# Sturm sweeps on eight Trainium2 cores: the matrices of segments 1 to 3 are built by GpSimd instead of VectorE

## The chip, the cores and the metric

The kernel runs on the 8 cores of one Trainium2 chip. Each core takes 8 of the 64 graphs of the batch, and all cores compute the same eigenvectors of the same 128x128 matrix for themselves. No core talks to another. The metric is the device time of the slowest core in microseconds, from one launch.

A core has five engines that run side by side and meet at semaphores: TensorE (PE, its weight loads PEld), VectorE (DVE), ScalarE (ACT), GpSimd (POOL) and SyncE (SP, which issues the DMAs).

## The reference, cut

Four graph layers with a residual and a layer norm each. The change touches only the part of the second layer that finds the eigenvalues of the normalised Laplacian of `adj`:

```python
def _L1_gnn_ref(features, A, W1, b1, W2, b2):
    deg = jnp.sum(A, axis=0) + jnp.sum(A, axis=1) - jnp.diagonal(A)
    d_inv_sqrt = jnp.where(deg > 0, jax.lax.rsqrt(deg), 0.0)
    L = jnp.diag(deg) - A
    L_norm = d_inv_sqrt[:, None] * L * d_inv_sqrt[None, :]
    _, U = jnp.linalg.eigh(L_norm)
    agg = jnp.einsum('mn,bnd->bmd', U.T, features)
    h = jax.nn.relu(agg @ W1 + b1)
    return jnp.einsum('nm,bmd->bnd', U, h @ W2 + b2)

x = _layernorm(x + _L0_gnn_ref(x, adj, ...))   # graph convolutions, then windowed LSTMs
x = _layernorm(x + _L1_gnn_ref(x, adj, ...))
x = _layernorm(x + _L2_gnn_ref(x, ..., adj, ...))
x = _layernorm(x + _L3_gnn_ref(x, adj, ...))   # attention
```

## The kernel before

The eigenproblem is solved in stages. A Householder loop (NSTEP = 126 steps) brings the matrix to tridiagonal form, with diagonal D and off-diagonals E. Three Sturm sweeps then bracket all 128 eigenvalues at once: each of the 128 partitions looks for its own eigenvalue and tries PTS = 8 shifts at a time. A twisted factorisation and a refinement give the eigenvectors, and the rest of the four layers follows.

**A sweep.** For every shift the kernel runs a recurrence of polynomials along the diagonal, from both ends at once (the index `d` of size 2), 64 levels each way. Two levels are taken together as a 2x2 matrix, so there are 32 matrices, cut into `SEGS` = 4 segments of `PAIRS` = 8. The matrices stand in the tile `G`, which lies in the memory of `wnat`, so the trace calls it wnat. Of a matrix, element [0, 0] doesn't depend on the shift and is written once: for segment 0 by VectorE, for segments 1 to 3 by ScalarE (`levels_spread`). The rest depends on the shift, and `build(s_, i)` writes it for a whole segment with five VectorE operations of 128 elements per partition:

- i = 0: even diagonal minus shift, into `G[:, seg, 0, 1]`
- i = 1: odd diagonal minus shift, into the helper tile `odd_diff`
- i = 2: the product of the two, into `G[:, seg, 1, 1]`
- i = 3: the odd difference times the even off-diagonal, into `G[:, seg, 1, 0]`
- i = 4: the odd off-diagonal added to `G[:, seg, 1, 1]`

**The order on VectorE** is written out by hand. Segment 0 is built ahead of the sweep. Then, for each matrix, the chain does one multiplication (`terms`, L1139) and one addition (`polys`, L1144), each of which waits for the one before it. The function `between(slot)` puts something independent in behind each of these 16 operations of a segment: in slots 0 to 3 of segment s the builds 0 to 3 of segment s + 1, in slot 15 its build 4, in slots 8 to 10 the rescaling, and in listed slots steps of the sign counts (`counts`) and of the LSTM of the first layer (`lstm`). The LSTM steps wait for gates from ScalarE (`gate_read`), which in turn waits for TensorE. At the seam of two segments the last two polynomials are rescaled (L1103), a count product follows (L1062), and the next segment's first `terms` reads the new matrices.

**Shifts.** They are written ahead of each sweep, by L970 for the first and L1204 for the other two, from the result of the sweep before.

**GpSimd** takes a square root in every Householder step (L471), with four selections behind the first four, and then has nothing until `z2_done`, behind the sweeps (L482).

Of the kernel before, what the change touches and what calls it, by code (L numbers as in the profile page):

```python
# [16 lines left out]
ALU = mybir.AluOpType  # L17
# [4 lines left out]
N = 128  # L22
# [4 lines left out]
PTS = 8  # L27
# [25 lines left out]
def build(nc, x, adj, Wg0, bg0, Wg1, bg1, Wih, Whh, bih, bhh, W1, b1, W2, b2, W3, b3, Wqkv, Wo, out):  # L53
# [3 lines left out]
    with ExitStack() as ctx:  # L57
# [48 lines left out]
        scl, mags = sbuf("scl", [N, 2 * PTS]), sbuf("mags", [N, 2, 2 * PTS])  # L106
        odd_diff = [sbuf(f"odd_diff{i}", [N, SEG // 2, 2, PTS]) for i in range(2)]
        cnt = sbuf("cnt", [N, PTS])
        cmpb = sbuf("cmpb", [N, N, PTS])
        changes = sbuf("changes", [N, SEG + 1, PTS])  # L110

# [68 lines left out]
        z2_done, root_done, twist_reached = sem("z2_done"), sem("root_done"), sem("twist_reached")  # L180
        twist_chain, sweep_chain, narrow = sem("twist_chain"), sem("sweep_chain"), sem("narrow")
        levels_set, levels_spread = sem("levels_set"), sem("levels_spread")
        width_set, diagonal_set = sem("width_set"), sem("diagonal_set")
        cmp_ready, cmp_summed, cmp_read = sem("cmp_ready"), sem("cmp_summed"), sem("cmp_read")
        lam_in, lam_out, vec_signed, vt_ready, eig_done = (sem(n) for n in
# [244 lines left out]
        def _(pool):  # L430
# [38 lines left out]
            for k in range(NSTEP):  # L469
                pool.wait_ge(sumsq_done, k + 1)  # L470
                pool.tensor_tensor(norm2[:, :], sumsq4[:, :], half_col[:, :], ALU.pow).then_inc(norm_done, 1)  # L471
                if k < 4:
                    select(k)


            def root(i, L):

# [320 lines left out]
        def _(v):  # L798
            n = [0]

            def step(ins):

                n[0] += 1
                ins.then_inc(e_vec, 1)
                v.wait_ge(e_vec, n[0])
# [161 lines left out]

            v.memset(es[:, 2:3], FIRST_STEP)
            step(v.tensor_scalar(es[:, 3:4], iota_p[:, :], WIDTH / N, es[:, 0:1], ALU.mult, ALU.add))
            step(v.tensor_scalar(shifts[:, :], steps_f[:, :], FIRST_STEP, es[:, 3:4], ALU.mult, ALU.add))  # L970

# [54 lines left out]
                def end(self):  # L1028
                    v.sem_clear(range(self.sem.num, self.sem.num + 1))

            def sweep(lstm_slots, count_slots):
                link = Link(sweep_chain)
                marks = {}

# [64 lines left out]
                for s_ in range(SEGS):  # L1099
                    P = polys[:, s_, :, :]  # L1100
                    if s_ > 0:
                        link.need(marks["state"])
                        marks["state"] = link.mark(v.tensor_tensor(  # L1103
                            P[:, 0:2, :], polys[:, s_ - 1, SEG:SEG + 2, :],
                            scl[:, :].unsqueeze(1).broadcast_to([N, 2, 2 * PTS]), ALU.mult))
                        neighbours(s_ - 1, 0)
                        if s_ == 1:
                            v.wait_ge(levels_spread, 1)
                        link.need(marks["state"])
                    else:  # L1110
                        link.need(marks[s_, 4])

                    def between(slot):

                        if slot in count_slots[s_]:
                            next(counts)
                        if s_ == SEGS - 1:
                            pass
                        elif slot < 4:
                            build(s_ + 1, slot)  # L1120
                        elif slot == PAIRS:
                            marks["mags"] = link.mark(v.scalar_tensor_tensor(
                                mags[:, :, :], P[:, PAIRS:PAIRS + 2, :], -1.0, P[:, PAIRS:PAIRS + 2, :], ALU.mult, ALU.max))
                        elif slot == PAIRS + 1:
                            link.need(marks["mags"])
                            marks["mag"] = link.mark(v.scalar_tensor_tensor(
                                mags[:, 0, :], mags[:, 0, :], TINY, mags[:, 1, :], ALU.max, ALU.max))
                        elif slot == PAIRS + 2:
                            link.need(marks["mag"])
                            marks["scale"] = link.mark(v.reciprocal(scl[:, :], mags[:, 0, :]))  # L1130
                        elif slot == SEG - 1:
                            build(s_ + 1, 4)
                        if slot in lstm_slots[s_]:
                            next(lstm)

                    for i in range(PAIRS):
                        if i > 0:
# [35 lines left out]
            v.wait_ge(wt_done, 8)  # L1173
            step(v.tensor_copy(G[:, 0:PAIRS, 0, 0, :, :], spread_n(slice(0, PAIRS))))
            v.wait_ge(diagonal_set, 2)
            link = sweep(((12,), (4, 5, 11), (4, 5, 11, 12), (7, 8, 9, 10, 11, 12, 13, 14)),
                         ((), (6, 7, 13), (6, 7, 13), (1, 2, 3, 13, 15)))


# [16 lines left out]
            step(v.scalar_tensor_tensor(es[:, 0:1], es[:, 4:5], FIRST_STEP, es[:, 0:1], ALU.mult, ALU.add))  # L1196

            EARLY, LATE = (4, 5, 6, 7), (11, 12, 13, 14)
            for slots, count_slots in (
                    ((LATE, EARLY, EARLY + LATE, (7, 8, 13, 14)), ((), (11, 12, 13), (), (0, 1, 2, 3, 4, 5, 10, 12))),  # L1200
                    ((EARLY + LATE, LATE, EARLY, (4, 5, 6, 7, 9, 10, 12, 14)), ((), (5, 6, 7), (11, 12, 13), (0, 1, 2, 11, 13)))):
                link = Link(narrow)
                link(v.tensor_scalar(es[:, 2:3], es[:, 2:3], 1.0 / (PTS + 1), None, ALU.mult))
                link(v.tensor_scalar(shifts[:, :], steps_f[:, :], es[:, 2:3], es[:, 0:1], ALU.mult, ALU.add))  # L1204
                inner = sweep(slots, count_slots)
                link(v.tensor_scalar(cnt[:, :], cnt[:, :], iota_p[:, :], None, ALU.is_le, ALU.add, accum_out=es[:, 4:5]))
                link(v.scalar_tensor_tensor(es[:, 0:1], es[:, 4:5], es[:, 2:3], es[:, 0:1], ALU.mult, ALU.add))
                inner.end()
                link.end()
# [497 lines left out]
```

## Time and profile before

| | us |
|---|---|
| median of 3 runs | 441.29 (441.20 to 441.33) |
| profiled execution, its own time | 440.55 |
| its span on the slowest core (core 3) | 438.8 |
| spans of the eight cores | 437.8 to 438.8 |
| Householder loop and what leads up to it | 0 to about 281 |
| the three sweeps with their shifts | about 286 to 366 |
| eigenvectors and the rest of the layers | 366 to 438.8 |

The profile is of one execution. Between its span and its time lie 1.75 us, in which no instruction of a core is recorded. In the timeline a row gives an instruction's start, its recorded duration, engine, line, operation, and output and input tiles. The recorded duration holds the latency of the instruction, so neighbours on one engine overlap in it: what an instruction costs its engine is read from one start to the next.

### The profile page before, as it was taken

What the parts mean: (1) busy time and instruction counts of PE and PEld (TensorE: products, weight loads), DVE (VectorE), ACT (ScalarE), POOL (GpSimd) and SP (SyncE); (2) the same over time, 40 slices, a digit from 0 to 9 for tenths busy, and PEclk for the clock granted to TensorE, in tenths of its full rate; (3) what the DMA queues carried; (4) which work ended last, traced back from release to release, by engine and by line L of the source; (5) the groups of instructions that cost most, each with busy time, mean ns of one, the idle gap of its engine ahead of it and who ended that gap; (6) DMA issues with size and microseconds to landing.
All of it is one profiled execution on the core that took longest, in us unless ns stands there. A gap on an engine that the chain in (4) does not pass through costs nothing.

```text
span 438.8 us, 6191 instructions; the slowest of 8 cores (437.8 to 438.8 us)
## 1 busy us (share of the span) xinstructions
PE 245.3 (56%) x1026; PEld 193.7 (44%) x1026; DVE 401.8 (92%) x3071; ACT 138.9 (32%) x506; POOL 88.3 (20%) x166
## 2 busy tenths in 40 slices
PE   3355565556543434444323233458787864688994
PEld 1243344444432323333222222327676754677882
DVE  5999999999998999999999999999989999995886
ACT  1333333333433322221111121164544331006344
POOL 3322222222222222222323223100000000010312
PEclk9999999999999999999999999998888888699998
DMA  5800000000000000000000000000000000000001
GB/s 158 167 2 1 1 2 0 1 1 1 1 1 2 0 1 1 1 1 1 1 1 1 1 1 1 1 0 1 1 1 0 3 0 1 2 0 1 1 1 48
DMA packets 5147, 4.47 MB, mean 10 GB/s; under 512 B 466, under 2 KB 4084, under 8 KB 5108
## 3 DMA queue, kind: packets, MB, share of 16 engines
q1 hardware_dynamic: 5108, 4.08, 3.9%
q14 instruction: 31, 0.25, 0.2%
q8 instruction: 8, 0.13, 0.1%
HBM read 3.56 MB, written 0.52 MB: 9 GB/s over the span
## 4 chain that ended last, share of the span: by engine, by line
DVE 65%; POOL 12%; PE 8%; issue 6%; ACT 6%; DMA 0%; DVEq 0%; POOLq 0%; ACTq 0%
POOL norm L471 12%; DVE junk_v L921 7%; DVE planes L928 7%; DVE hc L910 6%; ACT junk_a L310 4%; DVE planes L911 4%; DVE planes L862 3%; DVE terms L1139 3%; PE bank L616 2%; DVE hc L913 2%; DVE upd L925 2%; DVE polys L1144 2%; DVE planes L866 2%; PE bank L623 2%; DVE inv_gam L915 2%
## 5 line engine op out<-in xcount | busy, mean ns | idle before, releaser
L583 PE MATMUL bank<-planes,prods 128*128 128x127 f32 (+62 forms) x252 | 86.9, 442 | 147.9 <-DVE zt L892 147.9
L583 PEld LDWEIGHTS bank<-planes,prods 128*128 128x128 f32 x252 | 63.1, 311 | 176.2 <-DVE zt L892 175.2
L471 POOL TENSOR_TENSOR norm<-sumsq,half_col 128x1 f32<-128x1 f32 x126 | 72.7, 577 | 201.1 <-ACT junk_a L310 109.2
L317 ACT ACTIVATE prods<-sumsq 128x1 f32<-128x1 f32 x126 | 25.5, 202 | 86.2 <-DVE AU L884 84.1
L616 PE MATMUL bank<-hid,WihT 128*128 128x128 f32 (+3 forms) x144 | 42.9, 458 | 9.5 <-DVE hid L1004 8.4
L310 ACT ACTIVATE junk_a<-planes 128x127 f32<-128x127 f32 (+62 forms) x63 | 17.8, 283 | 78.7 <-DVE planes L928 77.6
L616 PEld LDWEIGHTS bank<-hid,WihT 128*128 128x128 f32 x144 | 31.7, 241 | 18.2 <-DVE hid L1004 9.9
L910 DVE SCALAR_TENSOR_TENSOR hc<-hc,norm,prods 128x4 f32<-128x4 f32 x126 | 28.0, 223 | 12.4 <-POOL norm L471 3.7
L350 ACT ACTIVATE gates<-bank,b_col 128x128 f32<-128x128 f32 (+3 forms) x72 | 27.8, 425 | 27.4 <-PE bank L623 21.8
L921 DVE SCALAR_TENSOR_TENSOR junk_v<-bank,hc,planes 128x127 f32<-128x127 f32 (+62 forms) x126 | 35.7, 283 | 0.0
L866 DVE SCALAR_TENSOR_TENSOR planes<-planes,upd 128x127 f32<-128x127 f32 (+62 forms) x126 | 35.4, 281 | 0.0
L928 DVE SCALAR_TENSOR_TENSOR planes<-planes,hc,bank 128x127 f32<-128x127 f32 (+62 forms) x126 | 35.3, 280 | 0.0
L862 DVE SCALAR_TENSOR_TENSOR planes<-planes,upd 128x127 f32<-128x127 f32 (+62 forms) x126 | 35.3, 280 | 0.0
L898 DVE SCALAR_TENSOR_TENSOR dxs<-planes 128x127 f32<-128x127 f32 (+62 forms) x126 | 27.6, 219 | 0.0
L911 DVE SCALAR_TENSOR_TENSOR planes<-norm,hc,planes 128x1 f32<-128x1 f32 x126 | 26.9, 214 | 0.0
L623 PE MATMUL bank<-hprev,WhhT 128*128 128x128 f32 (+2 forms) x96 | 19.9, 364 | 7.8 <-DVE hprev L1004 7.8
L639 PE MATMUL bank<-ident 128*128 128x128 f32 x128 | 18.8, 297 | 8.3 <-DVE rpoly L1264 7.8
L482 POOL TENSOR_TENSOR es<-es,nhalf 128x1 f32<-128x1 f32 x1 | 0.6, 585 | 107.5 <-DVE gam L1357 107.5
L623 PEld LDWEIGHTS bank<-hprev,WhhT 128*128 128x128 f32 x96 | 17.6, 239 | 10.4 <-DVE hprev L1004 9.8
L902 DVE SCALAR_TENSOR_TENSOR hc<-hc,planes 128x4 f32<-128x4 f32 x126 | 20.5, 162 | 1.3 <-DVE dxs L898 1.1
L1139 DVE TENSOR_TENSOR terms<-wnat,polys 128x64 f32<-128x64 f32 x96 | 21.2, 221 | 0.4
L639 PEld LDWEIGHTS bank<-ident 128*128 128x128 f32 x128 | 17.5, 212 | 8.9 <-DVE rpoly L1264 8.0
(406 smaller groups left out, 615.2 us busy)
## 6 DMA issues: line engine op xcount, KB each, us to landing
xs<-in_x SPq DMA_DIRECT2D x2, 256.0 KB, 3.9
out<-wnat SPq DMA_DIRECT2D x4, 128.0 KB, 2.2
W_sb<-in_L_gnn_W SPq DMA_DIRECT2D x1, 192.0 KB, 3.2
Wqkv_sb<-in_L_gnn_Wqkv SPq DMA_DIRECT2D x1, 192.0 KB, 3.5
Wg_sb<-in_L_gnn_Wg SPq DMA_DIRECT2D x2, 64.0 KB
W_sb<-in_L_gnn_W SPq DMA_DIRECT2D x2, 64.0 KB, 2.9
adj_sb<-in_adj SPq DMA_DIRECT2D x1, 64.0 KB, 1.9
Wo_sb<-in_L_gnn_Wo SPq DMA_DIRECT2D x1, 64.0 KB, 2.8
```

The source lines that it names most:

```text
L310: act.activation(junk_a[:, q:N], xrow[k % 2][:, q:N], ACT.Square, scale=2.0, accum_out=sumsq4[:, :])\
L471: pool.tensor_tensor(norm2[:, :], sumsq4[:, :], half_col[:, :], ALU.pow).then_inc(norm_done, 1)
L583: pe.matmul(bank_y[k % 2][:, q:N], prods[k % 2][:, z:z + 1].broadcast_to([N, N]), Bm[:, q:N], start=True, stop=True)\
L616: mm = pe.matmul(out_k[k].rearrange("p (b w) -> p b w", w=nw), WihT[:, 4 * (p - 1) + gate, :], windows(p, L, s), start=True, stop=s == 0)
L623: pe.matmul(out_k[k], WhhT[:, 4 * (p - 1) + gate, :], hprev[L][:, 0:w], start=False, stop=True).then_inc(gate_done, 1)
L639: pe.matmul(bank[spare][:, 0:N], ident[:, :], ident[:, :], start=True, stop=True)
L862: return own(v.scalar_tensor_tensor(NQ[:, k + 1:N], x_q, upd[:, 1:2], NQ[:, k + 1:N], ALU.mult, ALU.add))
L866: v.scalar_tensor_tensor(Bm[:, k + 1:N], x_q, upd[:, 0:1], Bm[:, k + 1:N], ALU.mult, ALU.add)\
L910: at_images = own(v.scalar_tensor_tensor(images, turned, norm2[:, :], sums[:, 0:4], ALU.mult, ALU.add))
L911: own(v.scalar_tensor_tensor(pivot, norm2[:, :], column(turned, at_beta), pivot, ALU.mult, ALU.add))
L921: at_step = own(v.scalar_tensor_tensor(junk_v[:, q:N], y, c, x_q, ALU.mult, ALU.mult, accum_out=step_y))
L928: v.scalar_tensor_tensor(nxt[:, q:N], x_q, step_y, y, ALU.mult, ALU.subtract).then_inc(x_ready, 1)
```

## The change

VectorE still builds segment 0 of each sweep. Segments 1 to 3 are built by GpSimd, once per sweep: five operations for segment 1 (128 elements) and five for segments 2 and 3 together (256 elements). They start when the shifts are written (`shifts_set`, a new semaphore), use helper tiles of their own (`pool_odd`), wait on one another through `pool_diffs`, and count up `pool_built` twice in each group. VectorE waits for `pool_built` ahead of segments 1 and 2. In `between` nothing takes the place of the builds.

```diff
+        pool_odd = [sbuf(f"pool_odd{i}", [N, PAIRS * (1 + i), 2, PTS]) for i in range(2)]
...
+            SWEEPS = 3
+            all_shifts = lambda pairs: shifts[:, :].unsqueeze(1).unsqueeze(1).broadcast_to([N, pairs, 2, PTS])
+            own_diffs = 0
+            for t in range(SWEEPS):
+                if t == 0:
+                    pool.wait_ge(levels_set, 1)
+                    pool.wait_ge(diagonal_set, 2)
+                pool.wait_ge(shifts_set, t + 1)
+                for i, (start, stop) in enumerate(((PAIRS, 2 * PAIRS), (2 * PAIRS, 4 * PAIRS))):
+                    seg, pairs = slice(start, stop), stop - start
+                    wide = lambda a: a[:, seg, :].unsqueeze(3).broadcast_to([N, pairs, 2, PTS])
+                    odd = pool_odd[i][:, :, :, :]
+                    pool.tensor_tensor(odd, wide(odd_D), all_shifts(pairs), ALU.subtract).then_inc(pool_diffs, 1)
+                    pool.tensor_tensor(G[:, seg, 0, 1, :, :], wide(even_D), all_shifts(pairs), ALU.subtract)\
+                        .then_inc(pool_diffs, 1)
+                    own_diffs += 2
+                    pool.wait_ge(pool_diffs, own_diffs)
+                    pool.tensor_tensor(G[:, seg, 1, 1, :, :], odd, G[:, seg, 0, 1, :, :], ALU.mult).then_inc(pool_diffs, 1)
+                    pool.tensor_tensor(G[:, seg, 1, 0, :, :], odd, wide(even_n), ALU.mult).then_inc(pool_built, 1)
+                    own_diffs += 1
+                    pool.wait_ge(pool_diffs, own_diffs)
+                    pool.tensor_tensor(G[:, seg, 1, 1, :, :], G[:, seg, 1, 1, :, :], wide(odd_n), ALU.add)\
+                        .then_inc(pool_built, 1)
...
-            step(v.tensor_scalar(shifts[:, :], steps_f[:, :], FIRST_STEP, es[:, 3:4], ALU.mult, ALU.add))
+            v.tensor_scalar(shifts[:, :], steps_f[:, :], FIRST_STEP, es[:, 3:4], ALU.mult, ALU.add).then_inc(shifts_set, 1)
+            v.wait_ge(shifts_set, 1)
...
+                        if s_ < SEGS - 1:
+                            v.wait_ge(pool_built, 4 * t + 2 * s_)
...
-                        elif slot < 4:
-                            build(s_ + 1, slot)
...
-                        elif slot == SEG - 1:
-                            build(s_ + 1, 4)
```

The shifts of the second and third sweep are signalled in the same way as those of the first.

VectorE at the start of segment 0 of a sweep, before (`wnat` is `G`, `terms` and `polys` are the chain):

```order
L1139 TENSOR_TENSOR terms<-wnat,polys 128x64 [waits sweep_chain]
L1043 TENSOR_TENSOR wnat<-level_D,shifts 128x8x16
L1144 TENSOR_TENSOR polys<-terms 128x32 [waits sweep_chain]
L1045 TENSOR_TENSOR odd_diff<-level_D,shifts 128x128
L1139 TENSOR_TENSOR terms<-wnat,polys 128x64 [waits sweep_chain]
L1048 TENSOR_TENSOR wnat<-odd_diff,wnat 128x8x16 [waits sweep_chain]
L1144 TENSOR_TENSOR polys<-terms 128x32 [waits sweep_chain]
L1050 TENSOR_TENSOR wnat<-odd_diff,level_n 128x8x16
L1139 TENSOR_TENSOR terms<-wnat,polys 128x64 [waits sweep_chain]
```

The same place with the change:

```order
L1166 TENSOR_TENSOR terms<-wnat,polys 128x64 [waits sweep_chain]
L1171 TENSOR_TENSOR polys<-terms 128x32 [waits sweep_chain]
L1166 TENSOR_TENSOR terms<-wnat,polys 128x64 [waits sweep_chain]
L1171 TENSOR_TENSOR polys<-terms 128x32 [waits sweep_chain]
L1166 TENSOR_TENSOR terms<-wnat,polys 128x64 [waits sweep_chain]
```

The four builds are gone, and the chain's operations stand next to one another. Segments 1 and 2 begin in the same way.

VectorE at the seam of segments 0 and 1 of a sweep, before:

```order
L1144 TENSOR_TENSOR polys<-terms 128x32 [waits sweep_chain]
L1053 TENSOR_TENSOR wnat<-wnat,level_n 128x8x16 [waits sweep_chain]
L1103 TENSOR_TENSOR polys<-polys,scl 128x32 [waits sweep_chain]
L1062 TENSOR_TENSOR cmpb<-polys 128x128
L1139 TENSOR_TENSOR terms<-wnat,polys 128x64 [waits sweep_chain,levels_spread]
```

The same seam with the change:

```order
L1171 TENSOR_TENSOR polys<-terms 128x32 [waits sweep_chain]
L1132 TENSOR_TENSOR polys<-polys,scl 128x32 [waits sweep_chain]
L1091 TENSOR_TENSOR cmpb<-polys 128x128
L1166 TENSOR_TENSOR terms<-wnat,polys 128x64 [waits sweep_chain,pool_built,levels_spread]
L1171 TENSOR_TENSOR polys<-terms 128x32 [waits sweep_chain]
```

Build 4 is gone there, and the first `terms` of the segment waits for GpSimd too.

GpSimd in one sweep with the change, where it had nothing before:

```order
L492 TENSOR_TENSOR pool_odd<-level_D,shifts 128x128 [waits shifts_set,diagonal_set,levels_set]
L493 TENSOR_TENSOR wnat<-level_D,shifts 128x8x16
L497 TENSOR_TENSOR wnat<-pool_odd,wnat 128x8x16 [waits pool_diffs]
L498 TENSOR_TENSOR wnat<-pool_odd,level_n 128x8x16
L501 TENSOR_TENSOR wnat<-wnat,level_n 128x8x16 [waits pool_diffs]
L492 TENSOR_TENSOR pool_odd<-level_D,shifts 128x256
L493 TENSOR_TENSOR wnat<-level_D,shifts 128x16x16
L497 TENSOR_TENSOR wnat<-pool_odd,wnat 128x16x16 [waits pool_diffs]
L498 TENSOR_TENSOR wnat<-pool_odd,level_n 128x16x16
L501 TENSOR_TENSOR wnat<-wnat,level_n 128x16x16 [waits pool_diffs]
```

Each of the ten reads two tiles, and they run behind `shifts_set`, beside segment 0 of the chain.

## Rows read from the trace of the kernel before

**Rows 1.** The page: engine totals, and the chain that ended last.

```profile
PE 245.3 (56%) x1026; PEld 193.7 (44%) x1026; DVE 401.8 (92%) x3071; ACT 138.9 (32%) x506; POOL 88.3 (20%) x166
...
DVE 65%; POOL 12%; PE 8%; issue 6%; ACT 6%; DMA 0%; DVEq 0%; POOLq 0%; ACTq 0%
```

**Rows 2.** One of five build groups, 286 to 366 us; busy us, mean ns | idle before.

```profile
L1045 DVE TENSOR_TENSOR odd_diff<-level_D,shifts 128x128 f32<-128x128 f32 x12 | 3.4, 286 | 0.0
```

**Rows 3.** Timeline of VectorE, first sweep: shifts, chain with builds, chain without.

```profile
285.58 0.23 DVE L970 TENSOR_SCALAR shifts<-steps_f,es 128x8 f32<-128x8 f32 x1
...
287.71 0.19 DVE L1144 TENSOR_TENSOR polys<-terms 128x32 f32<-128x32 f32 x1
287.81 0.28 DVE L1045 TENSOR_TENSOR odd_diff<-level_D,shifts 128x128 f32<-128x128 f32 x1
288.01 0.22 DVE L1139 TENSOR_TENSOR terms<-wnat,polys 128x64 f32<-128x64 f32 x1
...
288.35 0.19 DVE L1144 TENSOR_TENSOR polys<-terms 128x32 f32<-128x32 f32 x1
...
288.91 0.19 DVE L1144 TENSOR_TENSOR polys<-terms 128x32 f32<-128x32 f32 x1
289.14 0.23 DVE L1139 TENSOR_TENSOR terms<-wnat,polys 128x64 f32<-128x64 f32 x1
289.40 0.19 DVE L1144 TENSOR_TENSOR polys<-terms 128x32 f32<-128x32 f32 x1
```

**Rows 4.** Timeline of VectorE at the seam of segments 0 and 1.

```profile
291.81 0.19 DVE L1144 TENSOR_TENSOR polys<-terms 128x32 f32<-128x32 f32 x1
291.92 0.28 DVE L1053 TENSOR_TENSOR wnat<-wnat,level_n 128x128 f32<-128x128 f32 x1
292.12 0.19 DVE L1103 TENSOR_TENSOR polys<-polys,scl 128x32 f32<-128x32 f32 x1
...
292.43 0.22 DVE L1139 TENSOR_TENSOR terms<-wnat,polys 128x64 f32<-128x64 f32 x1
```

**Rows 5.** VectorE's waits, 286 to 366 us: total, times, longest.

```profile
DVE gates L987 <- ACT gates L350: 1.1, 2, 0.9
```

**Rows 6.** Timeline of GpSimd in the first microseconds.

```profile
1.90 0.20 POOL L439 MEMSET ones<- 128x128 f32 x1
2.04 0.10 POOL L439 MEMSET nhalf<- 128x4 f32 x1
...
2.60 0.29 POOL L448 TENSOR_SCALAR_AFFINE_SELECT beside<-beside 128x128 f32<-128x128 f32 x1
```

**Rows 7.** Timeline of both: GpSimd starting inside a VectorE operation with two inputs.

```profile
3.02 0.29 DVE L811 SCALAR_TENSOR_TENSOR lap<-adj_sb,ident 128x128 f32<-128x128 f32 x1
3.04 0.42 POOL L453 TENSOR_SCALAR_AFFINE_SELECT half_ident<-half_ident 128x128 f32<-128x128 f32 x1
...
11.91 0.28 DVE L892 SCALAR_TENSOR_TENSOR zt<-planes 128x126 f32<-128x126 f32 x1
11.99 0.61 POOL L471 TENSOR_TENSOR norm<-sumsq,half_col 128x1 f32<-128x1 f32 x1 [1.51 <-ACT junk_a L310]
```

**Rows 8.** One line of GpSimd, 100 to 150 us: shortest, median, longest in ns.

```profile
L471 POOL TENSOR_TENSOR norm<-sumsq,half_col x23: 548/549/590, 100.2 to 148.8; 128x1 f32<-128x1 f32 x23
```

**Rows 9.** Timeline of both: a GpSimd selection ahead of two VectorE operations.

```profile
10.19 0.29 POOL L461 TENSOR_SCALAR_AFFINE_SELECT mask<-adj_sb 128x128 f32<-128x128 f32 x1
10.26 0.23 DVE L910 SCALAR_TENSOR_TENSOR hc<-hc,norm,prods 128x4 f32<-128x4 f32 x1 [0.17 <-POOL norm L471]
10.42 0.21 DVE L911 SCALAR_TENSOR_TENSOR planes<-norm,hc,planes 128x1 f32<-128x1 f32 x1
...
12.57 0.29 POOL L466 TENSOR_SCALAR_AFFINE_SELECT adj3T<-adjT 128x128 f32<-128x128 f32 x1
12.68 0.22 DVE L910 SCALAR_TENSOR_TENSOR hc<-hc,norm,prods 128x4 f32<-128x4 f32 x1
12.81 0.22 DVE L911 SCALAR_TENSOR_TENSOR planes<-norm,hc,planes 128x1 f32<-128x1 f32 x1
```

More of the change, by code:

```diff
@@ L182, in build @@
         levels_set, levels_spread = sem("levels_set"), sem("levels_spread")
+        shifts_set = sem("shifts_set")
+        pool_built = sem("pool_built")
+        pool_diffs = sem("pool_diffs")
         width_set, diagonal_set = sem("width_set"), sem("diagonal_set")
@@ L1029, in end, with sweep @@
                     v.sem_clear(range(self.sem.num, self.sem.num + 1))
-            def sweep(lstm_slots, count_slots):
+            def sweep(t, lstm_slots, count_slots):
                 link = Link(sweep_chain)
@@ L1175, in _ @@
             v.wait_ge(diagonal_set, 2)
-            link = sweep(((12,), (4, 5, 11), (4, 5, 11, 12), (7, 8, 9, 10, 11, 12, 13, 14)),
+            link = sweep(0, ((12,), (4, 5, 11), (4, 5, 11, 12), (7, 8, 9, 10, 11, 12, 13, 14)),
                          ((), (6, 7, 13), (6, 7, 13), (1, 2, 3, 13, 15)))
@@ L1198, in _ @@
             EARLY, LATE = (4, 5, 6, 7), (11, 12, 13, 14)
-            for slots, count_slots in (
+            for t, (slots, count_slots) in enumerate((
                     ((LATE, EARLY, EARLY + LATE, (7, 8, 13, 14)), ((), (11, 12, 13), (), (0, 1, 2, 3, 4, 5, 10, 12))),
-                    ((EARLY + LATE, LATE, EARLY, (4, 5, 6, 7, 9, 10, 12, 14)), ((), (5, 6, 7), (11, 12, 13), (0, 1, 2, 11, 13)))):
+                    ((EARLY + LATE, LATE, EARLY, (4, 5, 6, 7, 9, 10, 12, 14)), ((), (5, 6, 7), (11, 12, 13), (0, 1, 2, 11, 13)))), 1):
                 link = Link(narrow)
                 link(v.tensor_scalar(es[:, 2:3], es[:, 2:3], 1.0 / (PTS + 1), None, ALU.mult))
-                link(v.tensor_scalar(shifts[:, :], steps_f[:, :], es[:, 2:3], es[:, 0:1], ALU.mult, ALU.add))
-                inner = sweep(slots, count_slots)
+                v.tensor_scalar(shifts[:, :], steps_f[:, :], es[:, 2:3], es[:, 0:1], ALU.mult, ALU.add).then_inc(shifts_set, 1)
+                v.wait_ge(shifts_set, t + 1)
+                inner = sweep(t, slots, count_slots)
                 link(v.tensor_scalar(cnt[:, :], cnt[:, :], iota_p[:, :], None, ALU.is_le, ALU.add, accum_out=es[:, 4:5]))
```

## The prediction, made before the changed kernel had run

> **What bounds the kernel now.** First the page [rows 1]: VectorE is busy 92% of the span and holds 65% of the chain that ended last, GpSimd is busy 20%. The GpSimd part of the chain (12%) is all L471, the root in the Householder loop, which the change doesn't touch. In the sweeps, from about 286 to 366 us, GpSimd has no instruction at all. So VectorE sets the time of the sweeps. Second, its waits there [rows 5]: on another engine it waited 1.1 us in two places, both for gates of the LSTM. For the rest VectorE is either streaming or waiting for its own last result. Third, and this decides what the builds are worth, the starts of neighbouring instructions in the chain [rows 3, 4].
>
> **What goes: 45 builds.** Three sweeps, three segments each (1, 2, 3), five builds. By recorded durations that is 45 x 0.286 = 12.9 us [rows 2]. That is not their price. The chain waits for its own results, and a build mostly fills that wait. With builds between, polys to terms took 288.01 - 287.71 = 0.30 us and terms to polys 288.35 - 288.01 = 0.34. Without, 289.14 - 288.91 = 0.23 and 289.40 - 289.14 = 0.26 [rows 3]. A build costs 0.07 behind polys and 0.08 behind terms. At the seam, polys to the rescaling took 292.12 - 291.81 = 0.31 [rows 4] against the same bare 0.23: 0.08. A segment saves 2 x 0.07 + 2 x 0.08 + 0.08 = 0.38, nine segments 3.4 us.
>
> Part of this goes into waits for LSTM gates, which come at their own time. The longer wait (0.9) stands in segment 0 of the second sweep, so what that segment saves ahead of it, 4 builds or 0.30, only lengthens it. The shorter one (0.2) stands in segment 2, behind one seam and four builds since the LSTM's last step: 0.38. For LSTM steps whose gates came just before they were wanted I allow 0.3 more, a choice, not a row. If nothing else happened: 3.4 - 0.3 - 0.4 - 0.3 = 2.4 us saved.
>
> **The waits.** `shifts_set` takes the place of a wait of the same kind, at nothing. `pool_built` adds a wait at six seams; behind it on VectorE stands the whole chain. The seam into segment 1 already carries an extra semaphore (`levels_spread`), and terms followed the rescaling there by 292.43 - 292.12 = 0.31 us with the count product between, no more than the filled 0.30 to 0.34 elsewhere [rows 3, 4]. So a wait that is met costs nothing. Is it met? Shifts are written at 285.58 and segment 1 is wanted at 292.43 [rows 3, 4]: 6.8 us for five operations, and about as much again for the other five.
>
> **What GpSimd's ten operations take.** The trace has no two-input GpSimd operation of this width; its roots are two-input but one element wide, and mostly computing. Bound it by the narrow and the wide ones there are [rows 6]: a memset of 128 columns took 0.20 and one of 4 columns 0.10, so a column is 0.8 ns; a selection, which reads and writes 128 columns, took 0.29. Two tiles must be read through, so 128 columns need at least 2 x 0.10 = 0.21 of reading and 256 need 0.41. As a whole operation, a selection with a second read is 0.29 + 0.10 = 0.39, and with 256 columns 0.59. Ten cost 5 x 0.39 + 5 x 0.59 = 4.9 us, and with four waits on own results perhaps 6 us. The five for segment 1 are done about 2.5 us behind the shifts, and all ten before segment 1 of the chain begins. The matrices are in time by a factor of over two.
>
> **What they do to VectorE: the deciding term.** The two engines can get in each other's way. In the first microseconds [rows 7] a selection that started 0.02 us behind a VectorE operation with two SBUF inputs took 0.42 instead of 0.29: it stood until that operation had streamed. The root at 11.99, started inside L892, took 0.61 against a median of 0.549 when VectorE's operations were shorter [rows 7, 8]. A root reads one element, so a fair sharing by elements couldn't cost it 0.06: it waited for a whole stream. So the exclusion, in this direction, is by whole operations. The other direction has hardly a row. In one place [rows 9] a selection started 0.07 ahead of L910 (two inputs), and L911 followed L910 by 0.16; where it started 0.11 ahead, L911 followed by 0.13. That is 0.03 us of delay for VectorE at the tail of a short read, and nothing once the read is over. It fits an exclusion that also works against VectorE, and it proves little.
>
> If it does, each GpSimd operation stops the chain for the time it reads. All chain operations read two tiles. By the bounds above it holds them 0.21 to 0.39 (128) or 0.41 to 0.59 (256); I take the middle, 0.30 and 0.50. Part of a hold falls into the gaps in which the chain waits for itself anyway: 0.1 each, since bare starts are 0.23 to 0.26 apart and a stream of 32 or 64 columns fills little of that. A sweep then loses 5 x 0.20 + 5 x 0.40 = 3.0 us, three sweeps 9.0. With the low holds it is 5 x 0.11 + 5 x 0.31 = 2.1, or 6.3; with the high ones 5 x 0.29 + 5 x 0.49 = 3.9, or 11.7. From this the 0.9 us wait of the second sweep goes, for its gates are ready by then, and so the 0.30 of that segment counts: the builds give 3.4 - 0.4 - 0.3 = 2.7. Net 9.0 - 0.9 - 2.7 = +5.4 us, between 6.3 - 3.6 = +2.7 and 11.7 - 3.6 = +8.1.
>
> The Trainium skill, page "SBUF — State Buffer", section "Who interferes with whom", has a rule that speaks against the change: a VectorE instruction with two SBUF inputs contends with a GpSimd instruction that reads SBUF, and the pair of ports is an exclusive lock, so that "the other **fully blocks** (not throttle)". The trace [rows 7] agrees for GpSimd as the one that waits; for VectorE as the one that waits no row here is large enough to show it. The page "GPSIMD Engine Reference", section "Elementwise — side-by-side cycle accounting", puts a two-input operation at 2.6 cycles per element of a 1.2 GHz clock; by it the reading alone would be an estimated 0.28 and 0.55 us, the loss some 10.5 us, and the result near the upper bound above.
>
> **Sum.** Against the profiled execution, 440.55 + 5.4 = 445.95 us. The median of the runs lies 0.74 above that execution, so 446.7 in its terms.
>
> **Rivals.** All in terms of the median; within 0.2% is within 0.9 us of 441.3, about what a measurement of this kernel can tell from no change.
>
> A, the forecast: exclusion by whole operations both ways. 446.7, from 444.0 to 449.4. For it: the whole-stream waits [rows 7], and the 0.03 us of delay [rows 9]. Against: VectorE might win whenever both want in, and GpSimd has slack to wait. Chance 0.53.
>
> B, faster: VectorE isn't held up. GpSimd waits for gaps, which it can afford by a factor of two. Then only the 2.4 us remain: 438.9. For it: in both cases [rows 7] it is GpSimd that waits, and VectorE's L811 kept its 0.29. Against: there VectorE had started first, so these rows can't tell. Chance 0.26.
>
> C, no change: both share by elements. GpSimd reads for 5 x 0.21 + 5 x 0.41 = 3.1 us per sweep, and VectorE, which wants the second input about a third of that time, loses 1.0, in three sweeps 3.1; less 0.9 of the gate wait and 2.7 of builds it is -0.5 to +1: 441.5. Against: 0.06 us for a one-element read. Chance 0.12.
>
> D, the matrices come late: GpSimd's operations with broadcast patterns take several times the bounds, and the chain stands at `pool_built`. It decides once five small operations take over 6.8 us or all ten over 12.6. With 1.0 and 1.9 us each and 1.1 of waits a sweep needs 15.6, 3 us too late, without exclusion 9 - 2.4 = +6.6, or 448, with it over 453. Against: a selection's 0.29. Chance 0.09.
>
> **How the numbers follow.** The likeliest is A, so 446.7. The range must take in B, since A and D alone hold 0.62, and at the top A's bound and a part of D and of slower reading: 438.0 to 453.0; A's own range is 444.0 to 449.4. Faster by over 0.2%: B and a little of C, 0.28. Slower: A, D and a little of C, 0.64. The rest, 0.08, within 0.2%.
>
> **What would show it.** The 45 builds gone from VectorE; bare starts of 0.23 and 0.26 in slots 0 to 3 where GpSimd is idle (segments 1 to 3). GpSimd's ten operations done within 6 to 8 us of the shifts. In segment 0 terms and polys with recorded durations of 0.4 to 0.7 instead of 0.22 and 0.19, or gaps ascribed to nobody, some 3 us per sweep: that is A. Segment 0 at bare pace: B. An idle VectorE ahead of the first terms of segment 1 or 2, released by GpSimd: D. The 0.9 us wait for gates in the second sweep gone under A, longer under B. The forecast is wrong if GpSimd's operations leave VectorE's starts alone, or if they hold it for more than 0.6 us each.

## The result, and the profile after

The changed kernel takes 446.68 us (median of 4 runs, 446.35 to 446.92), the kernel before 441.25 beside it. The ratio is 1.0126, with a 95% interval of 1.0114 to 1.0139: slower by 1.26%. The profiled execution took 446.78 us, with a span of 445.1 us on its slowest core.

The page of the changed kernel, engine totals and the chain that ended last:

```profile
PE 246.3 (55%) x1026; PEld 195.6 (44%) x1026; DVE 406.2 (91%) x3026; ACT 139.1 (31%) x506; POOL 105.2 (24%) x196
...
DVE 66%; POOL 13%; PE 8%; issue 6%; ACT 6%; DVEq 0%; POOLq 0%; ACTq 0%
```

VectorE has 45 instructions fewer (3026 for 3071), and yet 4.4 us more of recorded busy time than in [rows 1]. GpSimd has its 30 new instructions and 17 us more. The shares of the chain hardly move, so the page alone doesn't say what happened. The timeline of both engines at the start of the first sweep does (start, duration, engine, line, operation):

```profile
285.79 0.23 DVE L998 TENSOR_SCALAR shifts<-steps_f,es 128x8 f32<-128x8 f32 x1
...
286.19 0.43 POOL L492 TENSOR_TENSOR pool_odd<-level_D,shifts 128x128 f32<-128x128 f32 x1 [6.31 <-DVE shifts L998]
286.32 0.45 DVE L1072 TENSOR_TENSOR wnat<-level_D,shifts 128x128 f32<-128x128 f32 x1
286.58 0.48 POOL L493 TENSOR_TENSOR wnat<-level_D,shifts 128x128 f32<-128x128 f32 x1
286.69 0.51 DVE L1074 TENSOR_TENSOR odd_diff<-level_D,shifts 128x128 f32<-128x128 f32 x1
...
288.42 0.71 POOL L492 TENSOR_TENSOR pool_odd<-level_D,shifts 128x256 f32<-128x256 f32 x1
288.64 0.58 DVE L1166 TENSOR_TENSOR terms<-wnat,polys 128x64 f32<-128x64 f32 x1
289.10 0.67 POOL L493 TENSOR_TENSOR wnat<-level_D,shifts 128x256 f32<-128x256 f32 x1
289.25 0.57 DVE L1171 TENSOR_TENSOR polys<-terms 128x32 f32<-128x32 f32 x1
289.85 0.72 POOL L497 TENSOR_TENSOR wnat<-pool_odd,wnat 128x256 f32<-128x256 f32 x1
289.85 0.80 DVE L1166 TENSOR_TENSOR terms<-wnat,polys 128x64 f32<-128x64 f32 x1
...
291.15 0.66 POOL L501 TENSOR_TENSOR wnat<-wnat,level_n 128x256 f32<-128x256 f32 x1
291.28 0.62 DVE L1166 TENSOR_TENSOR terms<-wnat,polys 128x64 f32<-128x64 f32 x1
291.94 0.19 DVE L1171 TENSOR_TENSOR polys<-terms 128x32 f32<-128x32 f32 x1
292.17 0.23 DVE L1166 TENSOR_TENSOR terms<-wnat,polys 128x64 f32<-128x64 f32 x1
292.42 0.19 DVE L1171 TENSOR_TENSOR polys<-terms 128x32 f32<-128x32 f32 x1
```

The engines take turns. Most VectorE operations start 0.1 to 0.2 us behind a GpSimd one (the `terms` at 289.85 starts with it), and each ends shortly behind the end of that one: 0.14 us for the 128 columns of a build (L493 ends at 287.06, L1074 at 287.20), 0.09 for the 64 of `terms` (289.13 and 289.22), 0.05 for the 32 of `polys` (289.77 and 289.82). So it stands until GpSimd is through and then streams its own columns. A `polys` of 32 columns is recorded at 0.57 us where [rows 3] have 0.19. From 291.94 on GpSimd is silent, and the bare starts of 0.23 and 0.25 that the prediction worked with are there.

To see all three sweeps at once, here are the distances between VectorE's starts, from the shifts to the first rescaling (segment 0 with its builds) and for the rest of the sweeps, up to the count at the end of the third. Each stretch is the median over cores 0, 1, 3, 4 and 7, in us; "the other stretches" adds up nine such medians. The rows below the second are the experiments.

| kernel | segment 0, first sweep | second | third | the other stretches | sum |
|---|---|---|---|---|---|
| before | 6.54 | 7.34 | 6.52 | 58.75 | 79.15 |
| changed | 9.27 | 8.92 | 9.20 | 58.30 | 85.69 |
| none | 6.14 | 7.27 | 6.11 | 56.51 | 76.03 |
| write_only | 6.14 | 7.29 | 6.12 | 56.52 | 76.07 |
| one_input | 6.80 | 7.49 | 7.42 | 56.88 | 78.59 |
| same_in2 | 8.67 | 8.34 | 8.76 | 58.41 | 84.18 |
| reduce | 8.42 | 8.38 | 9.00 | 57.41 | 83.21 |
| wide | 9.69 | 9.30 | 9.44 | 58.82 | 87.25 |
| seg3 | 7.60 | 7.38 | 7.48 | 57.63 | 80.09 |
| both | 9.95 | 9.83 | 9.92 | 60.81 | 90.51 |
| slots | 6.54 | 6.24 | 6.51 | 58.92 | 78.21 |

The sweeps are 6.5 us longer by these five cores and 5.9 by all eight; the medians of the runs differ by 5.4, the two profiled executions by 6.2. So the loss is in the sweeps. The difference between 6.5 and 5.9 lies in the stretch between the first two sweeps. On some cores it is 0.7 to 0.9 us longer than on the others, with and without the change (on three of eight in either kernel, and in `none` too), and the five cores hold three of those in the changed kernel and two before. Segment 0 of the first and third sweep is the same by five cores and by eight.

Some executions have cores that run at a lower granted clock and take longer (in the run `both`, below, four cores at 0.90 with 455 us beside four at 0.94 with 449), so the times of some experiments scatter by more than their effect, and for those the table decides.

VectorE's waits for other engines in the changed kernel, against [rows 5] (total, times, longest):

```profile
DVE gates L1016 <- ACT gates L354: 2.0, 3, 1.5
```

The wait of 0.9 us in segment 0 of the second sweep is gone. A longer one came up in segment 2:

```profile
333.82 0.18 DVE L1171 TENSOR_TENSOR polys<-terms 128x32 f32<-128x32 f32 x1
335.52 0.33 DVE L1016 TENSOR_TENSOR gates<-gates 128x168 f32<-128x168 f32 x1 [1.52 <-ACT gates L354]
```

These gates come from 24 multiplications of TensorE, and TensorE works almost without a pause there (6.52 of 6.60 us). Busy time by engine of that stretch, with the granted clock behind the brackets of POOL (the third number from the end), in the changed kernel:

```profile
329.00:335.60 6.60, 6.52 (x24) 6.33 (x24) 4.88 (x31) 2.55 (x8) 0.00 (x0) 0.54 0.00 1
```

and in the kernel before:

```profile
325.50:331.10 5.60, 5.53 (x24) 5.22 (x24) 5.38 (x36) 2.37 (x8) 0.00 (x0) 0.70 0.00 0
```

The same 24 took 6.5 instead of 5.5 us, at a granted clock of 0.54 against 0.70 of 2.4 GHz: close to the lower of its two levels (1.2 GHz, 0.5) in the one, a mix of both in the other. Ahead of the stretch TensorE had been idle for 2.8 us with the change and for 1.6 before. The microsecond goes with the clock, and VectorE waits for it. This is core 7; the other seven cores of the changed kernel show 0.74 to 0.80 in that stretch, and no wait for gates over 0.7 us in the sweeps.

### The profile page after: what moved, and what is told of

It is laid out like the page before. It is cut to its first block, busy times and chain, and to the rows that moved or that the text cites. A ratio compares the mean times of both kernels' runs of the same rounds, so it can differ in the third digit from the quotient of the medians.

```text
span 445.1 us, 6180 instructions; the slowest of 8 cores (443.4 to 445.1 us)
## 1 busy us (share of the span) xinstructions
PE 246.3 (55%) x1026; PEld 195.6 (44%) x1026; DVE 406.2 (91%) x3026; ACT 139.1 (31%) x506; POOL 105.2 (24%) x196
## 4 chain that ended last, share of the span: by engine, by line
DVE 66%; POOL 13%; PE 8%; issue 6%; ACT 6%; DVEq 0%; POOLq 0%; ACTq 0%
POOL norm L475 11%; DVE junk_v L949 7%; DVE planes L956 7%; DVE hc L938 6%; ACT junk_a L314 4%; DVE planes L939 4%; DVE terms L1166 4%; DVE planes L890 3%; DVE polys L1171 3%; DVE hc L941 2%; DVE upd L953 2%; PE bank L651 2%; PE bank L644 2%; DVE planes L894 2%; DVE inv_gam L943 2%
## 5 line engine op out<-in xcount | busy, mean ns | idle before, releaser
L644 PE MATMUL bank<-hid,WihT 128*128 128x128 f32 (+3 forms) x144 | 42.1, 452 | 12.5 <-DVE hid L1033 11.4
L1166 DVE TENSOR_TENSOR terms<-wnat,polys 128x64 f32<-128x64 f32 x96 | 25.1, 261 | 1.1
L667 PEld LDWEIGHTS bank<-ident 128*128 128x128 f32 x128 | 18.4, 224 | 7.0 <-DVE rpoly L1292 7.0
L1171 DVE TENSOR_TENSOR polys<-terms 128x32 f32<-128x32 f32 x96 | 20.3, 211 | 1.2
```

The source lines that it names most:

```text
L644: mm = pe.matmul(out_k[k].rearrange("p (b w) -> p b w", w=nw), WihT[:, 4 * (p - 1) + gate, :], windows(p, L, s), start=True, stop=s == 0)
L667: pe.matmul(bank[spare][:, 0:N], ident[:, :], ident[:, :], start=True, stop=True)
L1166: at_terms = link.mark(v.tensor_tensor(terms[:, :, :, :], G[:, PAIRS * s_ + i, :, :, :, :].rearrange("p r c d f -> p r c (d f)"), P[:, 2 * ...
```

## The experiments

The theory going in was that of the forecast: GpSimd and VectorE exclude one another by whole operations at the second input of VectorE. The rivals were that the new order itself costs time, that any GpSimd operation or its writes are to blame, and that writes into the tile that the chain reads are. Where a ratio is too wide, the table above, which is from one profiled execution of each kernel, decides.

**none: nobody builds segments 1 to 3.** GpSimd fills the matrices once, and of the six waits for `pool_built` the three ahead of segment 1 stay, long met; all else is the changed order.

```diff
-            for t in range(SWEEPS):
-                ...
+            pool.memset(G[:, PAIRS:4 * PAIRS, 0, 1, :, :], 1.0)
+            pool.memset(G[:, PAIRS:4 * PAIRS, 1, :, :, :], 1.0).then_inc(pool_built, 1)
```

> Nobody builds the matrices of segments 1 to 3: GpSimd fills them with ones once and VectorE runs the changed order. The part of the computation left out is those 45 builds. This is the ceiling of what any other engine could give by taking them over. Theory (the loss is VectorE held up by GpSimd's reads): segment 0 of each sweep runs at bare pace, and the kernel is faster than before by 3.4 us less what LSTM gates give back: 1.5 to 2.6 us, about 439. Rival (the changed order itself or its extra waits cost VectorE time): the time stays above 441.

The ratio is 0.9951 (0.9893 to 1.001), too wide to tell. The sweeps take 76.03 us against 79.15 before, 3.1 less, and segment 0 of the first sweep 6.14 against 6.54. The expectation of 1.5 to 2.6 was too low: the builds are worth their 3.4 us nearly in full, and the gates give back 0.3. The changed order costs nothing. This is also about the ceiling for any other engine that takes over the builds: 0.7%.

**write_only: GpSimd writes as much, and reads nothing.**

```diff
-                    pool.tensor_tensor(odd, wide(odd_D), all_shifts(pairs), ALU.subtract).then_inc(pool_diffs, 1)
+                    pool.memset(odd, 1.0).then_inc(pool_diffs, 1)
```

(and the other four alike)

> The changed kernel with each of GpSimd's ten operations per sweep replaced by a fill of the same tile, shape and place in the order, so GpSimd writes as much as before and reads nothing; the matrices of segments 1 to 3 are left out of the computation. Theory (it is the reading of GpSimd that holds VectorE's second input): no stalls in segment 0, time within 0.5 us of the run that builds nothing, about 439. Rival (any GpSimd operation, or its writes into the same tile, holds VectorE): five fills of 0.20 and five of 0.30 us per sweep, 7.5 us in three, so 443 to 446.

The ratio is 0.9932 (0.9895 to 0.9969), and every stretch of the table is within 0.02 us of the run that builds nothing. Timeline of one core, fills beside the chain:

```profile
287.24 0.23 DVE L1166 TENSOR_TENSOR terms<-wnat,polys 128x64 f32<-128x64 f32 x1
287.36 0.31 POOL L497 MEMSET wnat<- 128x256 f32 x1
287.50 0.19 DVE L1171 TENSOR_TENSOR polys<-terms 128x32 f32<-128x32 f32 x1
287.61 0.31 POOL L498 MEMSET wnat<- 128x256 f32 x1
287.73 0.23 DVE L1166 TENSOR_TENSOR terms<-wnat,polys 128x64 f32<-128x64 f32 x1
```

Bare pace, with GpSimd busy throughout. On all eight cores, not one VectorE operation beside the 240 fills is longer than in `none` by more than 0.01 us. This kernel also has all six waits of the changed one. Neither GpSimd's presence, nor its semaphores, nor its writes into the tile that the chain reads hold VectorE. It is the reading.

**one_input: GpSimd reads one tile instead of two.**

```diff
-                    pool.tensor_tensor(odd, wide(odd_D), all_shifts(pairs), ALU.subtract).then_inc(pool_diffs, 1)
+                    pool.tensor_scalar(odd, wide(odd_D), 0.5, None, ALU.subtract).then_inc(pool_diffs, 1)
```

> The changed kernel with each GpSimd operation reading one tile instead of two (a number in place of the second tile); the matrices of segments 1 to 3 are therefore left out of the computation. Theory (held for as long as GpSimd reads): half as much is read, the operations are shorter, 0.29 and 0.39 us by the selections, and VectorE loses about half of the 3.0 us per sweep: 4.5 us in three, less 0.9 and about 1.6 that the builds give: 443 to 444. Rival (GpSimd with one input doesn't hold VectorE at all): 439.

The ratio is 0.9979 (0.9922 to 1.0036). By the sweeps it is 2.6 us above the run that builds nothing, not 4.5. The timeline of one core shows when VectorE is held and when not:

```profile
285.92 0.55 POOL L492 TENSOR_SCALAR pool_odd<-level_D 128x128 f32<-128x128 f32 x1 [6.33 <-DVE shifts L998]
286.03 0.33 DVE L1072 TENSOR_TENSOR wnat<-level_D,shifts 128x128 f32<-128x128 f32 x1
...
287.67 0.53 POOL L498 TENSOR_SCALAR wnat<-pool_odd 128x128 f32<-128x128 f32 x1
287.81 0.22 DVE L1166 TENSOR_TENSOR terms<-wnat,polys 128x64 f32<-128x64 f32 x1
288.07 0.19 DVE L1171 TENSOR_TENSOR polys<-terms 128x32 f32<-128x32 f32 x1
...
288.67 0.85 POOL L492 TENSOR_SCALAR pool_odd<-level_D 128x256 f32<-128x256 f32 x1
288.79 0.35 DVE L1166 TENSOR_TENSOR terms<-wnat,polys 128x64 f32<-128x64 f32 x1
289.17 0.19 DVE L1171 TENSOR_TENSOR polys<-terms 128x32 f32<-128x32 f32 x1
...
289.49 0.85 POOL L493 TENSOR_SCALAR wnat<-level_D 128x256 f32<-128x256 f32 x1
289.54 0.38 DVE L1151 SCALAR_TENSOR_TENSOR mags<-polys 128x32 f32<-128x32 f32 x1
```

The GpSimd operations became longer (0.53 and 0.85 us against 0.43 to 0.48 and 0.66 to 0.72). VectorE is still held, but only in the first part of them: of 0.85 us, VectorE's `terms` is through 0.47 behind GpSimd's start and its `mags`, which takes 0.18 bare, 0.43 behind it, and what starts later runs at its bare time. It is no single case. Over the eight cores 119 of the 120 operations of 256 columns lengthen a VectorE operation with two inputs, by 0.19 us in the median and up to 0.25; of the 120 with 128 columns 56 do, by 0.04 to 0.10; and no VectorE operation that starts over 0.4 us behind GpSimd's start is held. Taking off the 0.14, 0.09 and 0.05 us in which VectorE streams 128, 64 and 32 columns of its own, the hold ends an estimated 0.3 us behind GpSimd's start with 128 columns (0.44 - 0.14) and 0.38 with 256. That is some 0.08 us more for 128 more columns, near the 0.8 ns a column at which the forecast let GpSimd read. So "held for as long as GpSimd reads" survives, if a one-input operation reads in its first part; no row shows the reading itself. What falls is that the recorded duration tells the hold, and both numbers expected were off.

**same_in2: two input streams of one and the same range.** It parts the number of streams from what they read. Four of the five operations are changed; the first two stand for the rest:

```diff
-                    pool.tensor_tensor(odd, wide(odd_D), all_shifts(pairs), ALU.subtract).then_inc(pool_diffs, 1)
-                    pool.tensor_tensor(G[:, seg, 0, 1, :, :], wide(even_D), all_shifts(pairs), ALU.subtract)\
+                    pool.tensor_tensor(odd, wide(odd_n), wide(odd_n), ALU.mult).then_inc(pool_diffs, 1)
+                    pool.tensor_tensor(G[:, seg, 0, 1, :, :], wide(even_n), wide(even_n), ALU.mult)\
```

> The changed kernel with four of the five GpSimd operations of each group reading one and the same range as both inputs, its product with itself; the matrices of segments 1 to 3 are left out of the computation. With one input GpSimd held VectorE little (segment 0 of the first sweep at 6.8 us against 9.3). Theory (what holds VectorE is that GpSimd has two input streams, whatever they read): as in the changed kernel, 9.3 us, about 446.5. Rival (it is the second tile or its address pattern): near the run with one input, 6.8 us, about 443.

The ratio is 1.0108 (1.0094 to 1.0122), segment 0 takes 8.67 us. The changed operations are a little shorter than in the changed kernel (0.61 for 0.67 us), and the loss with them:

```profile
288.52 0.61 POOL L493 TENSOR_TENSOR wnat<-level_n 128x256 f32<-128x256 f32 x1
288.68 0.50 DVE L1171 TENSOR_TENSOR polys<-terms 128x32 f32<-128x32 f32 x1
```

The hold is back, and `polys` takes 0.50 us again. What makes the hold last to the end is two input streams, whatever they read.

**reduce: VectorE with one input.** In segment 0 the addition of the two terms becomes a reduction over them.

```diff
-                            P[:, 2 * i + 2:2 * i + 4, :], terms[:, :, 0, :], terms[:, :, 1, :], ALU.add))
+                        if s_ == 0:
+                            ins = v.tensor_reduce(P[:, 2 * i + 2:2 * i + 4, :],
+                                                  terms[:, :, :, :].rearrange("p r c f -> p r f c"), AX.X, ALU.add)
```

> The changed kernel, but in segment 0 of each sweep the chain's addition (polys) is a reduction over the two terms: one input of 64 elements in place of two of 32. Nothing is left out. Theory (only a VectorE operation with two inputs is held by a GpSimd operation with two): the reductions pass at their bare pace while GpSimd runs, so VectorE completes a pair instead of one operation per wide GpSimd operation; segment 0 falls from 9.2 us to 7.9 (8 additions cost 0.03 us more each), three sweeps 3.9 us less than the changed kernel, about 443. Rival (VectorE is held whatever it reads): segment 0 at 9.2 us or slightly more, 447.

```profile
288.64 0.67 POOL L493 TENSOR_TENSOR wnat<-level_D,shifts 128x256 f32<-128x256 f32 x1
288.80 0.22 DVE L1172 TENSOR_REDUCE polys<-terms 128x32 f32<-128x64 f32 x1
289.06 0.34 DVE L1166 TENSOR_TENSOR terms<-wnat,polys 128x64 f32<-128x64 f32 x1
...
290.07 0.68 POOL L498 TENSOR_TENSOR wnat<-pool_odd,level_n 128x256 f32<-128x256 f32 x1
290.24 0.22 DVE L1172 TENSOR_REDUCE polys<-terms 128x32 f32<-128x64 f32 x1
```

The reductions pass right through a GpSimd operation, at the same 0.20 to 0.23 us beside GpSimd as without it, and the next `terms` is held only for what is left. So VectorE is held only in an operation with two inputs. The gain was smaller than expected: segment 0 at 8.4, 8.4 and 9.0 us, not 7.9, and the ratio 1.0117 (1.0076 to 1.0159) can't be told from the change's own. In the third sweep LSTM steps with two inputs stand in segment 0 too, and they are held as before. The sweeps are 2.5 us shorter than the changed kernel's.

**wide: five operations of 384 elements.** One group in place of two, `for i, (start, stop) in enumerate(((PAIRS, 4 * PAIRS),))`, with the waits to match.

> The changed kernel with one group of five GpSimd operations of 384 elements per sweep in place of 128 and 256. Nothing is left out. Theory (VectorE completes one operation per GpSimd operation, so what counts is GpSimd's total time less the bare time of as many VectorE operations): five operations of about 0.90 us (0.43 and 0.67 extrapolated) with 0.1 of own waits are 4.7 us, in which VectorE gets through its five segment-0 builds, 1.3 us; 3.4 us lost per sweep instead of 3.1: segment 0 at 9.5 us, about 447.5. Rival (arbitration costs a fixed amount per operation): half as many operations, half the loss, about 442.

The sweeps take 87.25 us, 1.6 more than with the change; segment 0 of the first is 9.69, close to the 9.5 expected and far from half the loss. The ratio is 1.0207 (1.0154 to 1.026). In the first sweep the operations take 0.92 to 1.00 us, and VectorE gets one in for each:

```profile
286.76 0.96 POOL L493 TENSOR_TENSOR wnat<-level_D,shifts 128x384 f32<-128x384 f32 x1
286.88 1.00 DVE L1074 TENSOR_TENSOR odd_diff<-level_D,shifts 128x128 f32<-128x128 f32 x1
287.81 1.00 POOL L497 TENSOR_TENSOR wnat<-pool_odd,wnat 128x384 f32<-128x384 f32 x1
```

**seg3: GpSimd builds segment 3 alone.** VectorE keeps the builds of segments 1 and 2.

```diff
-                for i, (start, stop) in enumerate(((PAIRS, 2 * PAIRS), (2 * PAIRS, 4 * PAIRS))):
+                for i, (start, stop) in enumerate(((3 * PAIRS, 4 * PAIRS),)):
```

> Only segment 3 is built by GpSimd, five operations of 128 per sweep; segments 1 and 2 stay with VectorE. Nothing is left out. Theory: 5 x 0.43 = 2.2 us of GpSimd beside the five builds of segment 0, bare 1.2 to 1.3: 0.9 to 1.0 us lost per sweep, 2.8 in three, of which the gate wait of the second sweep takes 0.9; the builds of one segment give 1.1: +0.8 us, about 442. Rival (loss in proportion to the elements moved, a third of 9.0): 3.0 - 0.9 - 1.1 = +1.0, which is the same within what can be told; the segment 0 of the first and third sweep then says it, 7.5 us by the first and the same by the second. What this run can tell is whether any split of the work is faster than before: by both theories none is.

Segment 0 takes 7.60 and 7.48 us in the first and third sweep, 1.06 and 0.96 more than before. Ratio 1.0021 (0.9997 to 1.0045), the sweeps 0.9 us longer. None of the three splits tried (all 384 elements, 128 and 256, 128 alone) wins, since even the smallest loses 1 us per sweep to save 0.4; that another start of GpSimd's work wouldn't win either isn't shown.

**both: VectorE builds everything, and GpSimd works into a tile of its own.** The changed kernel with the builds back in `between` and GpSimd's output in `pool_G`.

> VectorE keeps all its builds in their slots, and GpSimd does its ten operations per sweep as well, into a tile of its own. This is the price of GpSimd's presence alone. Theory (whole-operation exclusion at the shared input): in segment 0 VectorE has builds that also read two tiles, so each GpSimd operation finds one of VectorE's waiting; some 3.0 to 4.0 us per sweep, 9 to 12 in three less the 0.9 us gate wait: 449 to 452. Rival (the loss in the changed kernel comes from GpSimd writing the tile that the chain reads, G): with GpSimd's output elsewhere no loss, about 441.

Segment 0 takes 3.4 us more than before in the first and third sweep. The sweeps take 11.4 more by the table, which holds two of the slowed cores (3 and 4), and about 10.5 on cores 0, 1, 6 and 7. The device time of 457 us is that of slowed cores; those four, with spans of 448.2 to 449.4, are 10 to 11 us above theirs before, which puts the kernel near 451 (an estimate), inside what the theory expected. The output elsewhere changes nothing: that rival is out.

**slots: the kernel before, without its longest gate wait.**

```diff
-                    ((LATE, EARLY, EARLY + LATE, (7, 8, 13, 14)), ((), (11, 12, 13), (), (0, 1, 2, 3, 4, 5, 10, 12))),
+                    (((11, 12, 13), EARLY + (8,), EARLY + LATE, (7, 8, 13, 14)), ((), (11, 12, 13), (), (0, 1, 2, 3, 4, 5, 10, 12))),
```

> Not the change but the kernel before, with one LSTM step of the second sweep moved from the last slot but one of segment 0, where it waits 0.9 us for gates, into segment 1, where the following four each go one slot later. Nothing is left out. Theory (that wait is on the path and its step isn't urgent): the 0.9 us goes, and up to 0.5 comes back, since the gates of segment 2 depend on the steps that now come 0.3 us later: 0.3 to 0.9 us faster, 440.5 to 441.0. Rival (the gates of segment 2 come from a busy TensorE and move with it): the 0.2 us wait there grows by as much, no change.

440.11 us against 440.93, ratio 0.9985 (0.9976 to 0.9994). It beats both kernels, by little. The wait of 0.9 us is gone from VectorE's list, the second sweep's segment 0 falls from 7.34 to 6.24 us, and 0.2 comes back later. It has nothing to do with GpSimd, but it is the part of the sweeps in which a wait, not work, was on the path.

## Why the prediction was right, point by point

**The time.** 446.7 was forecast, 446.68 measured. That is closer than the steps deserve: the allowance for gates, the length of a hold with what is taken off it, and the waits for TensorE missed.

**The builds' price.** Forecast 3.4 us, of which 2.4 would stay if nothing else happened. The none run shows 3.1. The price per build from starts (0.07 and 0.08) held: the stretches without a wait are 0.36 to 0.41 shorter in `none`, for 0.38 forecast. The allowance of 1.0 for gates was mis-sized: 0.3 measured, which is what the wait in the second sweep swallowed; the 0.4 of segment 2 and the 0.3 "a choice, not a row" didn't come.

**The deciding term.** The prediction said that GpSimd "holds them 0.21 to 0.39 (128) or 0.41 to 0.59 (256)", took 0.30 and 0.50, and took off 0.1 per hold for gaps, for a loss of 3.0 us per sweep. Against the run that builds nothing, segment 0 lost 3.13 us in the first sweep and 3.09 in the third, and 1.65 in the second, where the gate wait stood in for the rest. Both factors were off in opposite directions. The operations take 0.43 to 0.48 and 0.66 to 0.72 us, above both upper ends, and hold VectorE to their end. But each hold also lets one VectorE operation through that would have cost 0.20 to 0.26 anyway, so 0.1 was too little. That 0.44 - 0.25 = 0.19 and 0.67 - 0.25 = 0.42 come out near the 0.20 and 0.40 of the sum is luck.

**What it is that excludes.** The whole-stream waits of [rows 7] gave the right reading, and the 0.03 us of [rows 9] was of the same kind though of no weight. The price was drawn from selections, which read one tile, and from "the time it reads". The runs put this in its place: a VectorE operation with two inputs is held to the end of a GpSimd operation with two (lengthened by 0.40 us in the median for 256 columns); beside a GpSimd operation with one input it is held too, but only until some 0.3 (128 columns) or 0.38 us (256) behind its start; beside a fill, or with one input of its own, it isn't held. The Trainium skill's page "SBUF — State Buffer", section "Who interferes with whom", says that a VectorE instruction with two SBUF inputs contends with a GpSimd instruction that reads SBUF, not with one that only writes. The trace agrees: all 240 two-input operations of the changed kernel and 119 of 120 wide one-input ones lengthen a VectorE operation, and no fill does. By the same section whoever is first has the shared ports for the whole instruction. For two against two the trace agrees; with one input of GpSimd VectorE gets in before the recorded end (three of its operations start inside one of 0.85 us, and one of them is held), and the measurement decides. By the Trainium skill's page "GPSIMD Engine Reference", section "Elementwise — side-by-side cycle accounting", two-input elements cost 2.6 cycles at 1.2 GHz, an estimated 2.2 ns. From 128 to 256 columns the trace adds 0.67 - 0.44 = 0.23 us, 1.8 ns a column. The 10.5 us of loss that the prediction derives from that page's rate is a slip: with its 0.28 and 0.55 the forecast's own sum gives 3 x (5 x 0.18 + 5 x 0.45) = 9.5. Nothing else rests on it.

**Waits.** `pool_built` was met at every seam: GpSimd was through at 291.8, 6.0 us behind the shifts, as forecast, and segment 1 began later. `shifts_set` cost nothing.

**The gate wait of the second sweep** went, as forecast, and its 0.9 us with it. What the prediction didn't have is that waits for TensorE grew elsewhere: outside segment 0, the changed kernel's stretches are 58.30 - 56.51 = 1.8 us longer than those of the none run. By all eight cores it is 1.2: 0.7 of the 1.8 is the long stretch between the first two sweeps, which the choice of cores brings in. Most of the rest is in the second sweep. On the core shown it is the 1.5 us wait in segment 2, at a clock of 0.54. That the clock differed is measured; what makes it differ wasn't tried.

**The sum.** In segment 0, forecast 7.8 us of loss over the three sweeps (3.0 + 3.0 + 3.0 less the 0.9 of the wait and the 0.3 that it had swallowed), measured 7.9. Gain of the builds, forecast 2.4, measured 3.1. Waits for TensorE, forecast none, measured 1.8 (1.2 by all cores). That is +5.4 against +6.5 in the sweeps (5.9 by all cores); between the profiled executions it is 6.2, and between the runs 5.4. So the last digit of the agreement is luck.

**The rivals.** B falls with the first timeline, and with it the idea that GpSimd would wait for gaps: it gets in each time VectorE has finished an operation. C falls with `polys` at 0.57 us. D falls with the seams. The prediction also said that it would be wrong if operations held VectorE "for more than 0.6 us each". In the sense of its sum, in which a hold is the whole time before the gap is taken off, those of 256 columns do, with 0.66 to 0.72; only the gap term kept the sum. The VectorE operations themselves got longer by less, 0.36 to 0.59.

## What to carry to other kernels

Work that fills the waits of a dependent chain costs its engine only what it adds between two starts, here 0.08 us of a recorded 0.29, so moving it away can win only that, and the engine that takes it over must not touch the chain. Before moving two-input element-wise work from VectorE to GpSimd beside a VectorE chain of two-input operations, count one full GpSimd operation for every VectorE operation while it runs, as was seen here at 128, 256 and 384 columns. A wait on the path, such as the gates of the second sweep, is the better target: moving one step was worth 0.15%, where moving 45 builds cost 1.3%.

## What the runs showed of the hardware that wasn't expected

- A GpSimd operation with two inputs holds a VectorE operation with two SBUF inputs until it ends (0.40 to 1.00 us in the first sweeps of these runs), also when both of its inputs are the same range. A GpSimd operation with one input holds it too, until about 0.3 us (128 columns) or 0.38 us (256) behind its start, though it is recorded at 0.53 and 0.85; the rest of it is free. GpSimd fills don't hold it at all, and a VectorE reduction with one input passes a two-input GpSimd operation at its normal 0.22 us.
- GpSimd's operation with a number and one tile is slower than that with two tiles: 0.53 against 0.43 to 0.48 us for 128 columns, 0.85 against 0.67 for 256.
